# Decoder layer on eight cores: attention gates made on chip, w2 products moved to two early units, the values' bank moved, identity products removed

## The chip, the cores and the metric

One Trainium2 chip, one program on all 8 of its cores, each core with its own data. No core speaks to another. The time is device microseconds of the slowest core, from one launch; it was measured twice for the kernel before. One further execution was taken with the hardware profiler, and the page and the trace are those of its slowest core (core 3) unless another core is named.

## The reference, cut to what matters

Input x is 4 x 512 x 128 (float32), the context 4 x 77 x 128. Three residual blocks follow one another, each on layer-normed x:

```python
# 1. causal self attention, 16 heads of 8
R = |i - j|;  R_hat = (1 + exp(v_h)) / (1 + exp(v_h - w_h * R))
scores = relu(q @ k^T) * R_hat;  masked above the diagonal
x = x + softmax(scores / sqrt(8)) @ val @ Wo + bo
# 2. cross attention on the 77 context rows, one head of 128
x = x + softmax((LN(x) Wq^T + bq)(ctx Wk^T)^T / sqrt(128)) @ (ctx Wv^T + bv) @ Wo^T + bo
# 3. feed-forward part, experts assigned by position
a = LN(x) * s + b;  x_attn = a @ attn_w^T + attn_b + LN(x)
h = gelu(x_attn @ w1[e] + b1[e]);  eo = h @ w2[e] + b2[e]
x = x + gelu(eo @ next_w^T + next_b)
```

What the change is about: the factor R_hat depends only on the distance i - j and the head. The kernel calls 1 / (1 + exp(v - w R)), a sigmoid, the gate; the constant 1 + exp(v) is put into q. The product w2[e] @ next_w^T depends on no row of x, and the kernel computes it once (w2n) so that h meets it in one product ("next").

## The kernel before, in words

Cores 2b and 2b + 1 share batch b. Each owns two query tiles of 128 rows, A and B, such that both have the same amount of causal work. All engines run their own instruction list in the order in which it is written; semaphores hand work over. Nothing is planned at run time.

**Units.** Self attention is cut into 8 units (loop over u, UNITS). A unit is 4 heads, one per group of 32 partitions. Units 0 to 3 (is_ax) do the 4 x 4 heads on two key tiles, X and A; units 4 to 7 do the same heads on three key tiles for tile B. Every unit has the same steps:
- TensorE scores (L887 for units 0 to 3, L892 for 4 to 7) into banks 0 to 3. It waits until VectorE has gated the unit before (`gated`), as the banks are the same.
- VectorE gates (L613, L623): score times gate, with the row maximum, into zbuf, for 4 heads; then shifts (L636, L641): relu and minus the maximum. There are 3 zbufs.
- TensorE turns zbuf block by block (L911), adds the causal mask on the diagonal (L915), into banks 4 and 5 in turn.
- ScalarE takes Exp (L438) of each turned block of 128 x 512 into probT.
- TensorE multiplies by the values (L933, L938), ScalarE copies (L446), TensorE turns back (L946, L947, L950), ScalarE saves (L451, L455).
The order on TensorE is scores(u+1), values(u-1), turns(u), turn_context(u-1). ScalarE follows the same order with o_copy(u-1), Exp of unit u, ctx_save(u-1).

**Beside the units.** The A tile's remaining chain (context, cross attention, feed-forward) is laid by hand into units 5, 6 and 7 by the table A_AT and into B's tail by A_AFTER. B's own chain, the tail, follows unit 7: context (L673), bias_rows (L961), context_turn (L972), attn_out, norms, cross attention, fnorm_turn (L998), xattn (L1004, L1006), up (L1012), hidden (L485), next (L1022), act (L488), y (L782), store.

**Gates before.** The gate tile holds for each of 16 heads four blocks of 128 columns. ScalarE makes blocks 0 and 1 of units 0 and 1 itself (make_gate, L399, 8 sigmoids of 128 x 256, ACT_UNITS = 2), and GpSimd zeroes them above the diagonal (mask_gate, L327). All else comes through memory: ScalarE computes a strip of distances once (L392), VectorE masks it (L567, L573), SyncE writes it to strip_scratch (L265), waits, and reads it back as overlapping rows of 512 bytes by eight DMAs (read_gate, L272): four of 256 KB for units 2 and 3 (blocks 0 and 1), then four of 512 KB for blocks 2 and 3 of all heads. After these SyncE issues w2T (L281) and w1 (L282), 512 KB each. In gates(u) VectorE waits for gate_loaded[0] and [1] in units 2 and 3, and for gate_loaded[2] in units 4 and 5, gate_loaded[3] in 6 and 7.

**Other places that the change touches.** keep_warm (L816) multiplies the identity by itself into a bank that nobody reads: 9 products ahead of the context products, 2 and 2 around turn_rows(0), and 10 in the tail (WARM_BEFORE: 1, 1, 2, 2, 2, 2); each is two entries in the trace. w2n_products (L867) wait for the last gated unit and stand on each side of values(7); their copies (L502) stand in ScalarE's list after o_copy(7). Values are projected into bank 5 (L833), the side products (L851 to L858) go into bank 6. v_copy (L592) is ahead of all gates on VectorE. ScalarE reads the side products (L425 to L428), loads the table of Exp (L384), and only then comes the first Exp.

Of the kernel before, what the change touches and what calls it, by code (L numbers as in the profile page):

```python
# [23 lines left out]
WINDOWS = ((1, 0, 2, 3), (1, 0, 2, 1))  # L24
NWIN = len(WINDOWS[0])
WIN = 2 * P
STRIP = NWIN * WIN
# [8 lines left out]
def decoder_program(nc, rows, proj, small_in, side_in, row_in, w1_in, w2T_in, out, CL, H):  # L36
# [27 lines left out]

    def shifts_before(u):
        return 2 * u if is_ax(u) else 2 * G + R * (u - G)


    ACT_UNITS = 2

    WARM = {"start": 9, "turn": 2}

    with ExitStack() as ctx:
# [3 lines left out]
        def sem(name):  # L77
# [38 lines left out]
        strip_mask = sb("strip_mask", [P, STRIP_COLS])  # L116
        gate = sb("gate", [P, G, R, NWIN * P])
# [66 lines left out]
        v_negated, head_sigmoid, mask_ready, strip_sigmoid, strip_ready, strip_written = (  # L184
            sem(n) for n in ("v_negated", "head_sigmoid", "mask_ready", "strip_sigmoid", "strip_ready",
                             "strip_written"))
        gate_made, gate_masked = sem("gate_made"), sem("gate_masked")
# [26 lines left out]
        NORM_BANK, K_BANK, Q_BANK, V_BANK, SIDE_BANK, CONTEXT_BANK = (4, 5), (6, 4), 7, 5, 6, 0  # L214
# [24 lines left out]
        W2N_BANK = (0, 1)  # L239

        def up_half(t, k):
            half = slice(k * FF // 2, (k + 1) * FF // 2)
            return half, bank[:, UP_BANKS[t][k], half]

        WARM_BEFORE = {"xscore": (7, 1), "xprob_turn": (6, 1), "xout": (6, 2), "fnorm_turn": (7, 2),
                       "xattn": (7, 2), "up": (6, 2)}
# [10 lines left out]
        def _(sp):  # L257
# [4 lines left out]
            sp.dma_start(row_sb[:, :], row_in).then_inc(ld_row, 16)  # L262

# [5 lines left out]
            def read_gate(units, windows, k):  # L269

                for w in windows:
                    sp.dma_start(gate[:, units, :, w * P:(w + 1) * P],  # L272
                                 bass.AP(tensor=strip_dram.tensor, offset=units.start * R * STRIP + w * WIN,
                                         ap=[[1, P], [STRIP, (units.stop - units.start) * R], [1, P]])
                                 ).then_inc(gate_loaded[k], 16)

            read_gate(slice(ACT_UNITS, 3), (0, 1), 0)
            read_gate(slice(3, G), (0, 1), 1)
            read_gate(slice(0, 2), (2, 3), 2)
            read_gate(slice(2, G), (2, 3), 3)  # L280
            sp.dma_start(w2T[:, :], w2T_in).then_inc(ld_w2, 16)  # L281
# [7 lines left out]
        def _(pool):  # L289
# [34 lines left out]
            def mask_gate(u):  # L324

                pool.wait_ge(gate_made, R * (u + 1))
                pool.affine_select(out=gate[:, u, :, P:2 * P], in_=gate[:, u, :, P:2 * P], compare_op=ALU.is_ge,  # L327
                                   fill=0.0, base=1 - P, pattern=[[0, R], [1, P]], channel_multiplier=1
                                   ).then_inc(gate_masked, 1)
# [7 lines left out]

            mask_gate(0)
            mask_q(1)
            mask_gate(1)  # L340
            mask_q(2)
            mask_q(3)

# [34 lines left out]
        def _(act):  # L378
# [3 lines left out]
            def load_table(func):  # L382
# [10 lines left out]
                                 scale=small[:, SM_SW:SM_SW + 1]).then_inc(strip_sigmoid, 1)  # L393
# [20 lines left out]
            k_copy(0)  # L414
            act.wait_ge(q_psum, 1)
            act.wait_ge(q_first, 1)
            nc.scalar.copy(q_all[:, :], bank[:, Q_BANK, 0:3 * P]).then_inc(q_copied, 1)
            for r in range(R):
                make_gate(1, r)
            k_copy(1)  # L420

# [78 lines left out]
            def w2n_copy(t):  # L500
                act.wait_ge(w2n_psum, t + 1)
                nc.scalar.copy(w2n[:, t, :], bank[:, W2N_BANK[t], :]).then_inc(w2n_done, 1)  # L502

            for u in range(UNITS):
# [16 lines left out]
                if u >= 1:  # L521
                    ctx_save(u - 1)
                for name in a_tail(u, "end"):
# [3 lines left out]
            w2n_copy(0)  # L527
            w2n_copy(1)
# [8 lines left out]
        def _(dve):  # L537
# [25 lines left out]
            first_stats(0)  # L563
            dve.wait_ge(ld_small, 16)
            dve.tensor_scalar(neg_v[:, :], small[:, SM_V:SM_SV + 1], -1.0, None, ALU.mult).then_inc(v_negated, 1)
            first_stats(1)
            dve.tensor_scalar(strip_mask[:, :], dist, 0.0, None, ALU.is_ge)  # L567
# [4 lines left out]
            dve.wait_ge(strip_sigmoid, 1)  # L572
# [580 lines left out]
```

## Time and profile before

| what | us |
|---|---|
| two timed runs | 89.92 and 91.85, median 90.89 |
| the profiled execution, device time of the slowest core | 88.85 |
| its span on core 3, first to last instruction | 87.1 |
| spans of cores 0 to 7 | 86.3, 81.7, 80.2, 87.1, 80.3, 86.0, 82.1, 85.4 |
| mean granted TensorE clock of cores 0 to 7 | 0.822, 0.895, 0.915, 0.882, 0.936, 0.861, 0.917, 0.880 |
| busy on core 3 | PE 64.4, weight loads 48.6, VectorE 44.6, ScalarE 32.3, GpSimd 13.1 |

The device time of the profiled execution holds 1.75 us more than the span: what lies around the first and the last instruction. The granted clock has two levels, 1.0 (2.4 GHz) and 0.5 (1.2 GHz). Where a line names a releaser after an arrow, the engine stood idle until that one was done.

### The profile page before, as it was taken

What the parts mean: (1) busy time and instruction counts of PE and PEld (TensorE: products, weight loads), DVE (VectorE), ACT (ScalarE), POOL (GpSimd) and SP (SyncE); (2) the same over time, 40 slices, a digit from 0 to 9 for tenths busy, and PEclk for the clock granted to TensorE, in tenths of its full rate; (3) what the DMA queues carried; (4) which work ended last, traced back from release to release, by engine and by line L of the source; (5) the groups of instructions that cost most, each with busy time, mean ns of one, the idle gap of its engine ahead of it and who ended that gap; (6) DMA issues with size and microseconds to landing.
All of it is one profiled execution on the core that took longest, in us unless ns stands there. A gap on an engine that the chain in (4) does not pass through costs nothing.

```text
span 87.1 us, 1514 instructions; the slowest of 8 cores (80.2 to 87.1 us)
## 1 busy us (share of the span) xinstructions
PE 64.4 (74%) x538; PEld 48.6 (56%) x538; DVE 44.6 (51%) x198; ACT 32.3 (37%) x80; POOL 13.1 (15%) x32
## 2 busy tenths in 40 slices
PE   2977989667885193039996946956999985999970
PEld 2956757346662081023852732823988663789850
DVE  0339325999998000397529597499005354522100
ACT  2436548672660043000632642641454117401030
POOL 7245213940000000000020200040000020310000
PEclk9999999999999858955599999999579999555899
DMA  0962166977465689976775000000000000001001
GB/s 8 252 188 101 2 45 54 225 146 74 28 43 59 79 147 195 147 67 52 106 258 214 8 0 8 0 4 0 0 0 8 0 0 0 0 0 30 0 0 30
DMA packets 7871, 5.61 MB, mean 64 GB/s; under 512 B 308, under 2 KB 7476, under 8 KB 7864
## 3 DMA queue, kind: packets, MB, share of 16 engines
q1 hardware_dynamic: 7576, 5.30, 36.0%
q10 hardware_dynamic: 288, 0.22, 0.8%
q8 instruction: 4, 0.07, 0.3%
q14 instruction: 3, 0.02, 0.1%
HBM read 5.32 MB, written 0.20 MB: 63 GB/s over the span
## 4 chain that ended last, share of the span: by engine, by line
PE 39%; DMA 31%; DVE 13%; SPq 7%; ACT 3%; issue 3%; POOL 1%; ACTq 0%; DVEq 0%
DMA gate<-strip_scratch 24%; PE bank L911 10%; SPq L272 7%; DMA small<-in_small 5%; DVE zbuf L623 5%; PE bank L1022 4%; PE bank L961 3%; PE bank L816 3%; PE bank L892 3%; PE bank L867 2%; PE bank L938 2%; DMA strip_scratch<-strip_e 2%; PE bank L1012 1%; PE bank L933 1%; PE bank L988 1%
## 5 line engine op out<-in xcount | busy, mean ns | idle before, releaser
L911 PE MATMUL bank<-ident,zbuf 128*128 128x128 f32 x80 | 15.5, 335 | 0.9 <-DVE zbuf L636 0.5
L438 ACT ACTIVATE probT<-bank 128x512 f32<-128x512 f32 x20 | 11.9, 597 | 8.1 <-PE bank L911 5.3
L911 PEld LDWEIGHTS bank<-ident,zbuf 128*128 128x128 f32 x80 | 11.5, 170 | 4.3 <-issue 2.9
L623 DVE CUSTOM_DVE_ANT_0 zbuf<-bank,gate,m_xb 128x384 f32<-128x384 f32 x16 | 8.9, 615 | 8.8 <-DMA gate<-strip_scratch 8.3
L816 PE MATMUL bank<-ident 128*128 128x128 f32 x46 | 9.7, 364 | 1.7 <-POOL ident L295 1.7
L446 ACT COPY o_sb<-bank 128x256 f32<-128x256 f32 (+1 forms) x8 | 2.5, 319 | 19.9 <-PE bank L933 14.5
L816 PEld LDWEIGHTS bank<-ident 128*128 128x128 f32 x46 | 8.8, 275 | 1.7 <-POOL ident L295 1.7
L892 PE MATMUL bank<-kT,q_m 32*128 32x384 f32 x32 | 4.4, 629 | 5.3 <-DVE m_b L623 5.1
L613 DVE CUSTOM_DVE_ANT_0 zbuf<-bank,gate 128x128 f32<-128x128 f32 x32 | 7.0, 284 | 0.0
L636 DVE SCALAR_TENSOR_TENSOR zbuf<-zbuf,m_ax 128x512 f32<-128x512 f32 x8 | 5.7, 756 | 0.1
L641 DVE TENSOR_SCALAR zbuf<-zbuf,m_b 128x384 f32<-128x384 f32 x16 | 5.6, 413 | 0.0
L933 PE MATMUL bank<-probT,v_all 128*9 128x128 f32 x64 | 3.3, 323 | 2.7 <-issue 2.7
L892 PEld LDWEIGHTS bank<-kT,q_m 32*128 32x128 f32 x32 | 1.5, 213 | 6.2 <-DVE m_b L623 5.5
L356 POOL TENSOR_TENSOR part_a<-ctx_ax,factor 128x144 f32<-128x144 f32 x1 | 0.6, 612 | 26.5 <-ACT ctx_ax L451 26.5
L384 ACT ACT_TABLE_LOAD x3 | 3.8, 1283 | 1.7 <-PEq L1140 1.7
L887 PE MATMUL bank<-kT,q_m 32*128 32x128 f32 x64 | 2.9, 294 | 2.1 <-DVE m_ax L613 1.1
L399 ACT ACTIVATE gate<-range_ax,neg_v,small 128x256 f32<-128x256 f32 x8 | 4.2, 591 | 0.0
L933 PEld LDWEIGHTS bank<-probT,v_all 128*9 128x9 f32 x64 | 1.5, 97 | 4.9 <-issue 4.5
L664 DVE SCALAR_TENSOR_TENSOR part_x<-ctx_ax,small,factor 128x144 f32<-128x144 f32 x2 | 0.7, 368 | 6.5 <-ACT factor L498 4.3
L887 PEld LDWEIGHTS bank<-kT,q_m 32*128 32x128 f32 x64 | 2.3, 185 | 3.1 <-issue 2.4
L938 PE MATMUL bank<-probT,v_all 128*9 128x128 f32 x96 | 3.4, 273 | 0.7 <-ACT ctx_b L455 0.7
L367 POOL TENSOR_TENSOR t_rstd<-t_rstd,mhalf 128x1 f32<-128x1 f32 x4 | 2.1, 552 | 11.2 <-DVE t_rstd L693 11.2
(166 smaller groups left out, 107.8 us busy)
## 6 DMA issues: line engine op xcount, KB each, us to landing
gate<-strip_scratch SPq DMA_DIRECT2D x4, 512.0 KB, 20.3
gate<-strip_scratch SPq DMA_DIRECT2D x4, 256.0 KB, 9.0
w2T<-in_w2T SPq DMA_DIRECT2D x1, 512.0 KB, 13.5
w<-in_w SPq DMA_DIRECT2D x1, 512.0 KB, 12.6
side<-in_side SPq DMA_DIRECT2D x1, 384.0 KB, 6.1
wproj<-in_proj SPq DMA_DIRECT2D x1, 192.0 KB, 4.3
side<-in_side SPq DMA_DIRECT2D x1, 170.0 KB, 5.0
res<-in_rows ACTq DMA_DIRECT2D x1, 128.0 KB, 3.0
```

Source lines behind the costliest of these rows:

```text
L272: sp.dma_start(gate[:, units, :, w * P:(w + 1) * P], bass.AP(tensor=strip_dram.tensor, offset=units.start * R * STRIP + w * WIN, ap=[[1, P ...
L438: nc.scalar.activation(probT[:, u % 2, k * 512:(k + 1) * 512], bank_of_turn(n), ACT.Exp).then_inc(exped, 1)
L613: last = dve.tensor_tensor_reduce(zbuf[:, u % ZBUFS, z:z + P], bank[:, r, k * P:(k + 1) * P], gate[:, u, r, ABOVE[k]][:, ::-1], 1.0, 0.0, ...
L623: last = dve.tensor_tensor_reduce(zbuf[:, u % ZBUFS, r * 3 * P:(r + 1) * 3 * P], bank[:, r, 0:3 * P], gate[:, i, r, P:4 * P][:, ::-1], 1.0 ...
L636: dve.scalar_tensor_tensor(out=z, in0=z, scalar=0.0, in1=top, op0=ALU.max, op1=ALU.subtract).then_inc(shifted, 1)
L641: dve.tensor_scalar(z, z, 0.0, m_b[:, r, u - G:u - G + 1], ALU.max, ALU.subtract).then_inc(shifted, 1)
L816: mm(bank[:, b, 0:P], ident[:, :], ident[:, :], start=True, stop=True)
L887: last = mm(bank[:, r, k * P:(k + 1) * P], q_m[rows_of[r], i, k * P:(k + 1) * P], kT[rows_of[r], k * P:(k + 1) * P], start=True, stop=True)
L892: last = mm(bank[:, r, 0:3 * P], q_m[rows_of[r], i, 2 * P:3 * P], kT[rows_of[r], P:4 * P], start=True, stop=True)
L911: last = mm(bank_of_turn(n)[:, r * P:(r + 1) * P], zbuf[:, u % ZBUFS, at:at + P], ident[:, :], start=(r == 0), stop=(r == R - 1 and not di ...
L933: last = mm(bank[32 * r:32 * r + VW, O_BANK, k * P:(k + 1) * P], v_all[:, slot, G * r + i, :], probT[:, u % 2, k * 512 + r * P:k * 512 + ( ...
L938: last = mm(bank[32 * r:32 * r + VW, O_BANK, 0:P], v_all[:, k + 1, G * r + i, :], probT[:, u % 2, k * 512 + r * P:k * 512 + (r + 1) * P], ...
```

## The change

The gates of units 2 and 3, blocks 0 and 1, are no longer read from memory. GpSimd computes their arguments (weigh_gate: four instructions of 128 x 256 a unit, range times w minus v), ScalarE takes one sigmoid of 128 x 1024 a unit (weighed_gate), and GpSimd masks all four units. ScalarE's own three gates of unit 1 move ahead of the copy of q, its fourth behind k_copy(1). The strip has two windows instead of four, and the mask on it goes. SyncE reads eight DMAs of 256 KB, one pair for each of units 4 to 7, and w2T is issued ahead of the strip's write. The w2n products stand at the ends of units 2 and 3, through bank 7 (TAIL_BANK), each followed by its copy on ScalarE. Values are projected into bank 6, the side products into bank 7, and v_copy stands behind unit 0's shifts. Every keep_warm product is gone.

```diff
-WINDOWS = ((1, 0, 2, 3), (1, 0, 2, 1))
-NWIN = len(WINDOWS[0])
+GATE_BLOCKS = 4
+STRIP_WINDOWS = ((2, 3), (2, 1))
 WIN = 2 * P
-STRIP = NWIN * WIN
+STRIP = 2 * WIN
...
+    def gates_before(u):
+        return sum(1 if k in WEIGHED_UNITS else R for k in range(u))
...
-    ACT_UNITS = 2
-    WARM = {"start": 9, "turn": 2}
+    WEIGHED_UNITS = (2, 3)
...
-        NORM_BANK, K_BANK, Q_BANK, V_BANK, SIDE_BANK, CONTEXT_BANK = (4, 5), (6, 4), 7, 5, 6, 0
+        NORM_BANK, K_BANK, Q_BANK, V_BANK, SIDE_BANK, CONTEXT_BANK = (4, 5), (6, 4), 7, 6, 7, 0
...
-        W2N_BANK = (0, 1)
+        W2N_UNITS = (2, 3)
...
-        WARM_BEFORE = {"xscore": (7, 1), "xprob_turn": (6, 1), "xout": (6, 2), "fnorm_turn": (7, 2),
-                       "xattn": (7, 2), "up": (6, 2)}
...
+            sp.dma_start(w2T[:, :], w2T_in).then_inc(ld_w2, 16)
...
-            def read_gate(units, windows, k):
-                for w in windows:
-                    sp.dma_start(gate[:, units, :, w * P:(w + 1) * P],
-                                 bass.AP(tensor=strip_dram.tensor, offset=units.start * R * STRIP + w * WIN,
-                                         ap=[[1, P], [STRIP, (units.stop - units.start) * R], [1, P]])
-                                 ).then_inc(gate_loaded[k], 16)
-            read_gate(slice(ACT_UNITS, 3), (0, 1), 0)
-            read_gate(slice(3, G), (0, 1), 1)
-            read_gate(slice(0, 2), (2, 3), 2)
-            read_gate(slice(2, G), (2, 3), 3)
-            sp.dma_start(w2T[:, :], w2T_in).then_inc(ld_w2, 16)
+            for i in range(G):
+                for w in range(2):
+                    sp.dma_start(gate[:, i, :, (2 + w) * P:(3 + w) * P],
+                                 bass.AP(tensor=strip_dram.tensor, offset=i * R * STRIP + w * WIN,
+                                         ap=[[1, P], [STRIP, R], [1, P]])).then_inc(gate_loaded[i], 16)
...
-                pool.wait_ge(gate_made, R * (u + 1))
+                pool.wait_ge(gate_made, gates_before(u + 1))
...
+            def weigh_gate(u):
+                pool.wait_ge(v_negated, 1)
+                for r in range(R):
+                    g = R * u + r
+                    pool.tensor_scalar(gate[:, u, r, 0:2 * P], range_ax[:, :], small[:, SM_W + g:SM_W + g + 1],
+                                       neg_v[:, g:g + 1], ALU.mult, ALU.add).then_inc(gate_weighed, 1)
             mask_gate(0)
             mask_q(1)
             mask_gate(1)
+            weigh_gate(2)
             mask_q(2)
+            weigh_gate(3)
             mask_q(3)
+            mask_gate(2)
+            mask_gate(3)
...
-                                 scale=small[:, SM_SW:SM_SW + 1]).then_inc(strip_sigmoid, 1)
+                                 scale=small[:, SM_SW:SM_SW + 1]).then_inc(strip_ready, 1)
...
             k_copy(0)
+            for r in range(3):
+                make_gate(1, r)
             act.wait_ge(q_psum, 1)
             act.wait_ge(q_first, 1)
             nc.scalar.copy(q_all[:, :], bank[:, Q_BANK, 0:3 * P]).then_inc(q_copied, 1)
-            for r in range(R):
-                make_gate(1, r)
             k_copy(1)
+            make_gate(1, 3)
+            def weighed_gate(u):
+                act.wait_ge(gate_weighed, R * (WEIGHED_UNITS.index(u) + 1))
+                nc.scalar.activation(gate[:, u, :, 0:2 * P], gate[:, u, :, 0:2 * P], ACT.Sigmoid
+                                     ).then_inc(gate_made, 1)
+            weighed_gate(2)
+            weighed_gate(3)
...
-                nc.scalar.copy(w2n[:, t, :], bank[:, W2N_BANK[t], :]).then_inc(w2n_done, 1)
+                nc.scalar.copy(w2n[:, t, :], bank[:, TAIL_BANK, :]).then_inc(w2n_done, 1)
...
+                if u in W2N_UNITS:
+                    w2n_copy(W2N_UNITS.index(u))
                 for name in a_tail(u, "end"):
                     stage(name, 0)
             factors("b")
             o_copy(UNITS - 1)
-            w2n_copy(0)
-            w2n_copy(1)
...
             first_stats(0)
+            first_stats(1)
             dve.wait_ge(ld_small, 16)
             dve.tensor_scalar(neg_v[:, :], small[:, SM_V:SM_SV + 1], -1.0, None, ALU.mult).then_inc(v_negated, 1)
-            first_stats(1)
...
-            dve.tensor_scalar(strip_mask[:, :], dist, 0.0, None, ALU.is_ge)
...
-            dve.wait_ge(strip_sigmoid, 1)
-            dve.tensor_tensor(strip_e[:, :], strip_e[:, :], strip_mask[:, :], ALU.mult).then_inc(strip_ready, 1)
...
+            def v_copy():
+                dve.wait_ge(v_psum, 1)
+                dve.tensor_copy(v_all[:, :, :, 0:HD], bank[:, V_BANK, :].rearrange("p (s h w) -> p s h w", h=H, w=HD)
+                                ).then_inc(v_copied, 1)
...
-                    if u >= ACT_UNITS:
-                        dve.wait_ge(gate_loaded[u - ACT_UNITS], 32)
                     dve.wait_ge(scored, u + 1)
                     for k in range(2):
-                        if u < ACT_UNITS and k == 0:
-                            dve.wait_ge(gate_made, R * (u + 1))
-                        if u < ACT_UNITS and k == 1:
+                        if k == 0:
+                            dve.wait_ge(gate_made, gates_before(u + 1))
+                        if k == 1:
...
-                    dve.wait_ge(gate_loaded[2 + i // 2], 32)
+                    dve.wait_ge(gate_loaded[i], 32)
...
+                if u == 0:
+                    v_copy()
...
-            def keep_warm(b, n):
-                for _ in range(n):
-                    mm(bank[:, b, 0:P], ident[:, :], ident[:, :], start=True, stop=True)
...
+                pe.wait_ge(k_copied, 1)
...
+                pe.wait_ge(q_copied, 1)
...
-                pe.wait_ge(gated, UNITS)
+                pe.wait_ge(side_ready, 1)
+                if t == 1:
+                    pe.wait_ge(w2n_done, 1)
                 for c in range(FC):
                     at = t * FF + c * P
-                    last = mm(bank[:, W2N_BANK[t], c * P:(c + 1) * P], w2T[:, at:at + P], mat["nwT"],
+                    last = mm(bank[:, TAIL_BANK, c * P:(c + 1) * P], w2T[:, at:at + P], mat["nwT"],
...
-                    pe.wait_ge(v_copied, 1)
+                    pe.wait_ge(normT_dve, 1)
...
-                    pe.wait_ge(side_ready, 1)
...
-                        pe.wait_ge(q_copied, 1)
+                        pe.wait_ge(w2n_done, 2)
...
-            keep_warm(3, WARM["start"])
             context_products()
-            keep_warm(3, WARM["turn"])
...
+                if u in W2N_UNITS:
+                    w2n_products(W2N_UNITS.index(u))
                 for name in a_tail(u, "end"):
                     stage(name, 0)
-            w2n_products(0)
             values(UNITS - 1)
-            w2n_products(1)
+            pe.wait_ge(gated, UNITS)
             turn_context(UNITS - 1)
             for k in range(2):
                 bias_rows(0, k)
             for name in STAGES:
-                if name in WARM_BEFORE:
...
-                    pe.wait_ge(w2n_done, 2)
```

## Rows read from the trace of the kernel before

**Rows 1.** The page: its first line and the granted TensorE clock in 40 slices.
```profile
span 87.1 us, 1514 instructions; the slowest of 8 cores (80.2 to 87.1 us)
...
PEclk9999999999999858955599999999579999555899
```

**Rows 2.** The chain that ended last: start us, us, what.
```profile
7.25 1.57 DMA strip_scratch<-strip_e
...
15.38 20.60 DMA gate<-strip_scratch
...
64.39 0.89 PE bank L867 x8
...
66.06 1.09 PE bank L867 x8
...
78.56 0.85 PE bank L816 x4
...
79.63 0.85 PE bank L816 x4
```

**Rows 3.** Timeline, VectorE from 27 us on: start us, us, what, idle before.
```profile
27.75 0.17 DVE L654 TENSOR_TENSOR below<-m_ax,top_a 128x16 f32<-128x16 f32 x1
...
36.21 0.62 DVE L623 CUSTOM_DVE_ANT_0 zbuf<-bank,gate,m_xb 128x384 f32<-128x384 f32 x1 [8.29 <-DMA gate<-strip_scratch]
...
44.88 0.37 DVE L664 SCALAR_TENSOR_TENSOR part_x<-ctx_ax,small,factor 128x144 f32<-128x144 f32 x1 [2.27 <-ACT ctx_ax L451]
...
66.11 0.47 DVE L676 TENSOR_TENSOR cnorm<-ctx_all,ctx_rec 128x24 f32<-128x24 f32 x4
...
67.44 0.18 DVE L673 RECIPROCAL ctx_rec<-bank 128x4 f32<-128x4 f32 x1 [0.86 <-PE bank L954]
```

**Rows 4.** Stretches: us, busy PE, PEld, DVE, ACT, POOL, granted clock, DMA, GB/s.
```profile
30.00:32.00 2.00, 1.92 (x15) 1.50 (x15) 0.00 (x0) 0.59 (x2) 0.00 (x0) 0.50 0.88 152
...
41.00:43.60 2.60, 2.60 (x16) 2.30 (x13) 1.62 (x6) 1.61 (x4) 0.00 (x0) 0.50 0.71 99
...
76.00:78.00 2.00, 2.00 (x10) 1.78 (x9) 0.69 (x2) 0.00 (x0) 0.52 (x2) 0.50 0.00 0
```

**Rows 5.** DMA issues of SyncE: count, KB each, median us from issue to landing.
```profile
gate<-strip_scratch SPq DMA_DIRECT2D x4, 512.0 KB, 20.3
gate<-strip_scratch SPq DMA_DIRECT2D x4, 256.0 KB, 9.0
w2T<-in_w2T SPq DMA_DIRECT2D x1, 512.0 KB, 13.5
```

**Rows 6.** Timeline, ScalarE from 12 to 19 us.
```profile
12.12 0.48 ACT L417 COPY q_all<-bank 128x384 f32<-128x384 f32 x1 [1.86 <-DVE q_m L589]
...
12.49 2.07 ACT L399 ACTIVATE gate<-range_ax,neg_v,small 128x256 f32<-128x256 f32 x4
...
16.66 1.28 ACT L384 ACT_TABLE_LOAD   x1
...
18.18 0.60 ACT L438 ACTIVATE probT<-bank 128x512 f32<-128x512 f32 x1
```

**Rows 7.** Timeline, TensorE: the first identity products, and four entries later.
```profile
1.69 4.21 PE L816 MATMUL bank<-ident 128*128 128x128 f32 x18 [1.69 <-POOL ident L295]
...
7.22 0.65 PE L816 MATMUL bank<-ident 128*128 128x128 f32 x4
```

**Rows 8.** Groups of GpSimd by shape: busy us, mean ns of one, idle before.
```profile
L335 POOL TENSOR_SCALAR q_m<-q_all,mask_c 128x384 f32<-128x384 f32 x3 | 1.7, 586 | 2.4 <-ACT q_all L417 2.4
...
L327 POOL TENSOR_SCALAR_AFFINE_SELECT gate<-gate 128x512 f32<-128x512 f32 x2 | 1.3, 640 | 3.0 <-ACT gate L399 3.0
...
L348 POOL TENSOR_SCALAR awT_s<-side 128x128 f32<-128x128 f32 x1 | 0.8, 804 | 0.0
```

**Rows 9.** Timeline, VectorE: the two shifts of unit 0, and of unit 1.
```profile
16.39 1.84 DVE L636 SCALAR_TENSOR_TENSOR zbuf<-zbuf,m_ax 128x512 f32<-128x512 f32 x2
...
19.95 1.29 DVE L636 SCALAR_TENSOR_TENSOR zbuf<-zbuf,m_ax 128x512 f32<-128x512 f32 x2
```

More of the change, by code:

```diff
@@ L115, in decoder_program @@
         strip_e = sb("strip_e", [P, STRIP_COLS])
-        strip_mask = sb("strip_mask", [P, STRIP_COLS])
-        gate = sb("gate", [P, G, R, NWIN * P])
+        gate = sb("gate", [P, G, R, GATE_BLOCKS * P])
         zbuf = sb("zbuf", [P, ZBUFS, 3 * R * P])
@@ L183, in decoder_program @@
             sem(n) for n in ("ident_zero", "ident_ready", "consts_ready", "range_ready", "causal_ready"))
[L184 to L187, printed above, removed]
+        v_negated, head_sigmoid, mask_ready, strip_ready, strip_written = (
+            sem(n) for n in ("v_negated", "head_sigmoid", "mask_ready", "strip_ready", "strip_written"))
+        gate_weighed, gate_made, gate_masked = sem("gate_weighed"), sem("gate_made"), sem("gate_masked")
         gate_loaded = [sem(f"gate_loaded{k}") for k in range(4)]
@@ L590, in _ @@
                               ).then_inc(q_first, 1)
-            dve.wait_ge(v_psum, 1)
-            dve.tensor_copy(v_all[:, :, :, 0:HD], bank[:, V_BANK, :].rearrange("p (s h w) -> p s h w", h=H, w=HD)
-                            ).then_inc(v_copied, 1)
+            def v_copy():
+                dve.wait_ge(v_psum, 1)
+                dve.tensor_copy(v_all[:, :, :, 0:HD], bank[:, V_BANK, :].rearrange("p (s h w) -> p s h w", h=H, w=HD)
+                                ).then_inc(v_copied, 1)
             ABOVE = {0: slice(0, P), 1: slice(P, 2 * P)}
@@ L848, in side_products @@
                 pe.wait_ge(consts_ready, 1)
-                pe.wait_ge(k_copied, 1)
+                pe.wait_ge(q_copied, 1)
                 b = bank[:, SIDE_BANK, :]
@@ L1024, in stage @@
                 last.then_inc(done[name][t], 1)
-            keep_warm(3, WARM["start"])
             context_products()
-            keep_warm(3, WARM["turn"])
             turn_rows(0)
-            keep_warm(3, WARM["turn"])
             pe.wait_ge(ld_proj, 16)
@@ L1072, in _ @@
             for name in STAGES:
-                if name in WARM_BEFORE:
-                    keep_warm(*WARM_BEFORE[name])
                 stage(name, 1)
                 if name == "xout":
-                    pe.wait_ge(w2n_done, 2)
                     for k in range(2):
@@ L1120 @@
         experts = [(b * QT + own[t]) % E for t in ("A", "B")]
-        dist = _np.concatenate([P * w + steps for w in WINDOWS[kind]]).astype(_np.float32)
+        dist = _np.concatenate([P * w + steps for w in STRIP_WINDOWS[kind]]).astype(_np.float32)
         small = _np.concatenate(
```

## The prediction, made before the changed kernel was run

> **What bounds the kernel now.** I read the page first: span 87.1, and a granted clock that falls to its lower level four times [rows 1]. Then the chain: one step holds 20.60 of the 87.1 us, a gate read issued at 15.38 that lands at 35.98 [rows 2]. The timeline of VectorE shows what it holds up: the small work after unit 3 ends at 27.92, and unit 4's first gate starts at 36.21, after 8.29 us of idleness that ends with that DMA [rows 3]. I call this start T. Before T the kernel waits for memory; behind T it runs through units 4 to 7 and B's tail, where no DMA is waited for. TensorE stood idle in that wait and came back at 0.50: 30 to 32 and 41 to 43.6 us are at the lower level [rows 4]. So the change is priced as three pieces: where T comes to lie, T to the end without w2n and identity products, and what the clock does.
>
> **T: the DMA side.** The reads before T shrink from 3 MB to the 0.5 MB of unit 4's pair. They start when the strip is written, at 8.82 before [rows 2]. VectorE's masking leaves the path (about 0.8 us earlier), but w2T now stands in the same queue ahead of the write. Bounds for w2T: nothing if the queue is idle, 13.5 us as it took behind the reads [rows 5]. I take 512 KB at the 152 GB/s of a busy stretch [rows 4], 3.4 us. Reads start at about 11.5. A 256 KB read took 9.0, a 512 KB one 20.3 behind others [rows 5], so unit 4's pair lands between 20.5 and 32; I take 21. The other three pairs follow while units 4 to 6 have not begun, w1 behind them is needed only in the tail. Eight gate DMAs are issued before and after, and SyncE has nothing else to do, so the issues cost nothing. w2T is needed at 28 and lands before 17.
>
> **T: the engines' side.** This takes the DMA's place. ScalarE works in order, and the first Exp now stands behind both wide sigmoids, which stand behind GpSimd. Before, ScalarE copied q at 12.12, made unit 1's four gates in 2.07, and the first Exp came at 18.18 [rows 6]. After:
> - The front. The layer norm's second half moves ahead (0.7 us earlier), but without identity products TensorE starts cold: the first 18 entries took 4.21, 234 ns each, four later ones 0.65, 162 ns each with the pipe's tail in it [rows 7]. About 3 us of front products at half the rate cost 1 to 2 us, partly in waits. I take the copy of q at 12.3; between 11.5 and 13.5.
> - Steps under 0.5 us without a group of their own (copies of k, of the side products, turn_context) are read off the same timeline. ScalarE copies q (0.48) and k (0.4), makes unit 1's last gate (0.52): 13.7. GpSimd masks unit 1 (0.64) [rows 8]: 14.4.
> - GpSimd's weigh_gate is not in the trace. Below: half of a 128 x 512 select, 0.32. Above: 0.80, the 128 x 128 multiply that ran beside VectorE [rows 8]. Nearest: 128 x 384 of the same operation, 0.586; for 256 columns I take 0.45. Eight are 3.6, and one mask_q between them 0.59: 18.6. VectorE shares a path with it: unit 0's two shifts took 1.84 while GpSimd was busy, unit 1's 1.29 without [rows 9]; I add 0.4 for GpSimd's part of such blocking: 19.0.
> - The sigmoid of 128 x 1024: above 2.07 (four of 256), below 0.60 (one of 512) [rows 6]; I take 1.0. The first hides beside GpSimd, the second ends at 20.0. Four copies of the side products (0.25 each less overlap, 0.8), the table (1.28) and its probe (0.2): first Exp at 22.3, against 18.18. This is +4.1, with ends +2.3 (0.32 each, sigmoids 0.60, no blocking) and +8 (0.80 each, sigmoids 2.07).
> - VectorE is then ahead and TensorE with ScalarE sets the pace: two Exps 1.25, values(0) 0.6, unit 1's turns with the mask 1.1, turn_context 0.3, scores(3) 0.75: 26.3. Then values(1) 0.6, turns 1.1, turn_context 0.4, w2n(0) 1.0: 29.4, scores(4) 0.95. VectorE's unit 3 gates end at 28.2, so w2n(0) delays scores(4) by 1.0 here. T = 30.5, against 36.21: **-5.7**. The DMA's 21 is not late.
>
> The masks of units 2 and 3 on GpSimd (0.64 each) end near 20.5, ahead of their use; the residual and bias work behind them is needed after 37. v_copy (0.7) moves off the path of unit 0's gates into VectorE's slack; if that slack is gone it costs 0.7. The bank moves only exchange waits on copies that are done by then (k and q copied before 13.3, values' products after). The waits of context_turn for both w2n copies (about 33.5) are met before 37. All at nothing.
>
> A rule of the Trainium skill speaks against the new GpSimd work: in "SBUF — State Buffer", Who interferes with whom, a VectorE instruction with two SBUF inputs contends with a GpSimd one that reads SBUF, and the later one fully blocks. The two shift rows agree. By the rule as written each of four shifts could hold GpSimd for its whole time, 2.6 us in place of my 0.4, and T would be 32.7.
>
> **T to the end.**
> - w2n(1) (1.0) stands in the way of scores(5) by about 0.9, but T to the context stage was 8.67 (36.21 to 44.88) [rows 3] with most of TensorE's work at 0.50. At full rate I count from T: scores(5) at 3.1, values(3) 4.9 with scores, turns up to 6.7 with the wait for the first Exp's bank, last Exp 7.05 to 7.1 and save: 7.35. **-1.3**; 0 if the clock is low here too.
> - The w2n products are on the chain with 0.89 and 1.09 [rows 2]. Beside the first runs unit 7's last Exp (0.60), which values(7) waits for: 0.3 is gained. Beside the second only a copy of 0.27: 0.7. But VectorE's early context ends at 66.58 and its next step started at 67.44 [rows 3]: at most 0.86 comes free. **-0.8**.
> - Of the tail's identity products, two groups of four entries are on the chain at the low clock, 0.85 each [rows 2]; the first goes whole, of the second the copy of fnormT (0.3) is next late: 0.6. Others fill waits; 0.1 more. **-1.55**.
> - The clock in the tail. TensorE ran at 0.50 from 76 to 78 though it was busy for all of it [rows 4], so identity products did not prevent that. Fewer products may bring the fall earlier and put off the return. A low level over the whole tail costs at most its products once more, some 3.5 us; none costs 0. **+1.0**.
> - The other cores start up to 1.2 us apart, and the slowest sets the time: **+0.4**.
>
> "TensorE: Matmul & The Clock Gate", What's actually happening, in the Trainium skill: throttled is the default, and activity releases it. The slow first products agree. By that rule alone the removal of every idle filler is a loss at both ends, the rival below.
>
> **Sum.** -5.7 - 1.3 - 0.8 - 1.55 + 1.0 + 0.4 = -7.95 on the profiled execution's 88.85: 80.9. The median of the runs shown, 90.89, is 2.3% above it, so I scale: **82.8**.
>
> **Rivals.**
> - GpSimd sets T. For it: ScalarE's order, and the blocking row. Against: 0.586 for 384 columns. At 0.80 each and 2.6 us of blocking, T is 35.5 at worst, middle 33.5: 83.9, scaled 85.8. Chance 0.17.
> - The clock takes back a part: low through the front and unit 1 (+2) and the whole tail (+3.5 in place of 1.0): 85.4, scaled 87.3. For it: the four falls [rows 1]. Against: units 0 to 3 keep TensorE nearly full. Chance 0.10.
> - The reads stay late because w2T (13.5) is ahead: T 35, as before; 85.4, scaled 87.4. Against: w2T's time was taken among 3 MB of small rows. Chance 0.04.
> - Slower than before: the clock stays low from the first product on. Units 0 to 3 go from 3.0 us each to more than 4 (+5), the front +1, the loss of the -1.3, products on the chain of units 5 to 7 once more (about +6) and the tail (+2.5 above mine): 80.9 + 15.8 = 96.7, scaled 98.9. It decides once some 60% of it comes true. Against: full level was held from 12 us on with real work. Chance 0.03.
> - The forecast, 0.63, its own range 80.3 to 85.0; 0.03 for better.
>
> **Range and chances.** 79.6 to 87.2 leaves out about 0.15. A measurement of this kernel tells about 2% from no change. Faster by over 2% (below 89.1): 0.63 + 0.03 + 0.17 + 0.09 + 0.02 = 0.94 less 0.01 for what I overlooked, 0.93. Within 2%: 0.04. Slower: 0.03.
>
> **What would show it.** Right: unit 4's first gate at 30 to 31.5, released by scores and no DMA; the first Exp near 22, behind the table load, which follows a wide sigmoid that waited for GpSimd; T to L664 near 7.4; no w2n product behind unit 7. Wrong: T above 33 or released by a DMA; weigh_gate above 0.7; a first Exp below 20; a clock at 0.50 through units 1 to 3 or from unit 7 to the end; end minus T above 50.9 (87.1 - 36.2).

## The result: no faster, and the profile after

The changed kernel takes 88.94 us (median of 43 runs, 88.18 to 89.4); beside it the kernel before took 89.88 (42 runs, 87.33 to 93.7). In some executions cores of one die run at a lower granted clock than the others, as cores 0 and 1 do in the profiled one (means of 0.757 and 0.755 against 0.811 to 0.853) and are left out of what is read from it; the ratios here and below compare undisturbed runs alone, and where too few were at hand, medians and ranges of all runs stand. The ratio is 1.010, 95% interval 1.006 to 1.015, about 1% slower, while the medians of all runs lie 1% the other way: the kernel before scatters over 6.4 us, and which of its runs are counted decides the sign. What holds either way is that the change is worth less than 2%, which I had called no change and given a chance of 0.04, and that the time is some 6 us above my 82.8 and outside my range of 79.6 to 87.2. I read core 3 here too; its span is 86.2.

The page of the changed kernel, core 3: its first line and the granted clock in 40 slices.
```profile
span 86.2 us, 1433 instructions; the slowest of 8 cores (84.2 to 88.6 us)
...
PEclk9999999999855599999999999975985555555555
```
Two things stand out against [rows 1]. A low stretch lies from 22.9 to 29.8 us, earlier than any on this core before, and the last ten slices are low without a break.

The timeline of the same core, GpSimd, ScalarE and VectorE, from 14 to 35 us.
```profile
14.69 3.11 POOL L333 TENSOR_SCALAR gate<-range_ax,small,neg_v 128x256 f32<-128x256 f32 x4
15.33 1.58 DVE L646 SCALAR_TENSOR_TENSOR zbuf<-zbuf,m_ax 128x512 f32<-128x512 f32 x2
...
17.78 0.57 POOL L325 TENSOR_SCALAR q_m<-q_all,mask_c 128x384 f32<-128x384 f32 x1
17.82 1.06 ACT L428 ACTIVATE gate<-gate 128x1024 f32<-128x1024 f32 x1 [3.84 <-POOL gate L333]
18.34 3.10 POOL L333 TENSOR_SCALAR gate<-range_ax,small,neg_v 128x256 f32<-128x256 f32 x4
19.23 1.33 DVE L646 SCALAR_TENSOR_TENSOR zbuf<-zbuf,m_ax 128x512 f32<-128x512 f32 x2
...
21.48 1.06 ACT L428 ACTIVATE gate<-gate 128x1024 f32<-128x1024 f32 x1 [2.59 <-POOL gate L333]
23.18 1.28 ACT L386 ACT_TABLE_LOAD   x1
...
24.59 1.05 ACT L450 ACTIVATE probT<-bank 128x512 f32<-128x512 f32 x2
...
25.69 1.04 PE L942 MATMUL bank<-probT,v_all 128*9 128x128 f32 x16 [5.62 <-ACT probT L450]
...
34.25 0.62 DVE L633 CUSTOM_DVE_ANT_0 zbuf<-bank,gate,m_xb 128x384 f32<-128x384 f32 x1
```
Unit 4 starts (T) at 34.25, and no DMA stands behind it; before it was 36.21 [rows 3]. Over cores 2 to 7 T is 34.0 to 34.8, where over all eight it was 30.0 to 36.2. The road there is the one I had traced, but longer: GpSimd's groups of four take 3.1 each, ScalarE waits 3.84 and 2.59 for them, the first Exp comes at 24.59 in place of 18.18 [rows 6], and TensorE idles 5.62 in front of values(0).

All instructions of that GpSimd line, core 3: ns min/median/max.
```profile
L333 POOL TENSOR_SCALAR gate<-range_ax,small,neg_v x8: 548/550/1502, 14.7 to 20.9; 128x256 f32<-128x256 f32 x8
```
It is not a slow instruction: six take 0.55, and one in each group takes 1.50. These two begin at 15.8 and 19.4, inside VectorE's pairs of shifts, which run from 15.33 and from 19.23.

Stretches of the same core (columns as in rows 4).
```profile
20.00:23.00 3.00, 0.07 (x4) 0.00 (x0) 1.77 (x12) 1.52 (x5) 3.00 (x5) 0.99 0.85 167
23.00:26.00 3.00, 0.31 (x8) 0.26 (x12) 2.12 (x8) 2.61 (x6) 2.39 (x4) 0.50 0.91 234
26.00:29.50 3.50, 3.50 (x31) 2.44 (x23) 0.00 (x0) 1.37 (x3) 0.00 (x0) 0.50 0.11 46
...
60.00:63.00 3.00, 1.78 (x31) 1.04 (x29) 1.33 (x7) 1.12 (x5) 0.00 (x0) 0.92 0.01 3
63.00:66.00 3.00, 3.00 (x12) 2.00 (x12) 0.67 (x3) 0.00 (x0) 0.00 (x0) 0.65 0.00 0
...
78.00:81.00 3.00, 2.46 (x11) 1.97 (x11) 0.35 (x1) 0.47 (x2) 0.00 (x0) 0.50 0.08 22
```
TensorE was almost idle from 20 to 26, and the work of unit 1 behind that ran at 0.50. From 63.9 on the clock is at 0.50 to the end.

The tail, from B's last context reciprocal to the end of the last y_out, on core 3: the changed kernel, and last the kernel before.
```profile
63.31 0.18 DVE L683 RECIPROCAL ctx_rec<-bank 128x4 f32<-128x4 f32 x1 [0.36 <-PE bank L963]
...
83.95 0.29 DVE L792 TENSOR_TENSOR y_out<-act_out,res 128x128 f32<-128x128 f32 x1 [5.26 <-ACT act_out L500]
...
84.84 0.29 DVE L782 TENSOR_TENSOR y_out<-act_out,res 128x128 f32<-128x128 f32 x1 [3.12 <-ACT act_out L488]
```
I call this step the tail here. It takes 20.9 us; before, from 67.44 [rows 3] to 85.13, it was 17.7. Over the cores it went from 16.0 to 17.7 up to 18.9 to 21.1. So what I expected is lost in two places. T is 3.75 us later than forecast (34.25 against 30.5). From the context stage to the last y_out core 3 took 42.95, where my terms gave 38.9 (40.25 before, less 1.35): 4 us more, nearly all of it in the tail.

### The profile page after: what moved, and what is told of

Read it like the earlier page. It is cut to its first block, busy times and chain, and to the rows that moved or that the text cites. A ratio compares the mean times of both kernels' runs of the same rounds, so it can differ in the third digit from the quotient of the medians.

```text
span 88.6 us, 1433 instructions; the slowest of 8 cores (84.2 to 88.6 us)
## 1 busy us (share of the span) xinstructions
PE 65.2 (74%) x492; PEld 47.8 (54%) x492; DVE 44.5 (50%) x196; ACT 34.0 (38%) x82; POOL 20.4 (23%) x42
## 4 chain that ended last, share of the span: by engine, by line
PE 58%; ACT 10%; POOL 9%; DVE 9%; issue 5%; DMA 5%; SPq 1%; DVEq 0%; POOLq 0%; ACTq 0%
PE bank L921 13%; POOL gate L333 7%; DMA side<-in_side 5%; PE bank L1031 5%; PE bank L970 4%; PE bank L1021 4%; PE bank L942 4%; PE bank L902 3%; ACT probT L450 3%; DVE zbuf L633 2%; PE bank L947 2%; PE bank L877 2%; PE bank L925 2%; ACT L386 1%; PE bank L1015 1%
## 5 line engine op out<-in xcount | busy, mean ns | idle before, releaser
L921 PE MATMUL bank<-ident,zbuf 128*128 128x128 f32 x80 | 15.0, 332 | 0.5 <-DVE zbuf L651 0.3
L450 ACT ACTIVATE probT<-bank 128x512 f32<-128x512 f32 x20 | 11.8, 594 | 7.4 <-PE bank L921 5.2
L942 PE MATMUL bank<-probT,v_all 128*9 128x128 f32 x64 | 3.4, 347 | 5.1 <-ACT probT L450 5.1
L333 POOL TENSOR_SCALAR gate<-range_ax,small,neg_v 128x256 f32<-128x256 f32 x8 | 6.2, 788 | 0.0
L942 PEld LDWEIGHTS bank<-probT,v_all 128*9 128x9 f32 x64 | 1.6, 104 | 6.9 <-ACT probT L450 5.3
L848 PE MATMUL bank<-side 128*128 128x77 f32 x2 | 0.7, 442 | 6.2 <-DMA side<-in_side 6.2
L369 POOL TENSOR_TENSOR t_rstd<-t_rstd,mhalf 128x1 f32<-128x1 f32 x4 | 2.1, 553 | 13.1 <-DVE t_rstd L703 13.1
L363 POOL TENSOR_TENSOR t_rstd<-t_rstd,mhalf 128x1 f32<-128x1 f32 x2 | 1.1, 552 | 17.4 <-DVE t_rstd L703 17.4
L947 PE MATMUL bank<-probT,v_all 128*9 128x128 f32 x96 | 3.9, 304 | 1.5 <-ACT ctx_b L467 1.5
L428 ACT ACTIVATE gate<-gate 128x1024 f32<-128x1024 f32 x2 | 2.1, 1057 | 6.4 <-POOL gate L333 6.4
L897 PE MATMUL bank<-kT,q_m 32*128 32x128 f32 x64 | 3.9, 375 | 0.8 <-DVE m_ax L623 0.8
L947 PEld LDWEIGHTS bank<-probT,v_all 128*9 128x9 f32 x96 | 2.5, 97 | 3.6 <-ACT probT L450 2.9
L1021 PE MATMUL bank<-xat,w 128*128 128x128 f32 x16 | 4.0, 429 | 0.5 <-DVE xat L788 0.5
```

The costliest lines, as they stand in the source:

```text
L333: pool.tensor_scalar(gate[:, u, r, 0:2 * P], range_ax[:, :], small[:, SM_W + g:SM_W + g + 1], neg_v[:, g:g + 1], ALU.mult, ALU.add).then_i ...
L450: nc.scalar.activation(probT[:, u % 2, k * 512:(k + 1) * 512], bank_of_turn(n), ACT.Exp).then_inc(exped, 1)
L921: last = mm(bank_of_turn(n)[:, r * P:(r + 1) * P], zbuf[:, u % ZBUFS, at:at + P], ident[:, :], start=(r == 0), stop=(r == R - 1 and not di ...
L942: last = mm(bank[32 * r:32 * r + VW, O_BANK, k * P:(k + 1) * P], v_all[:, slot, G * r + i, :], probT[:, u % 2, k * 512 + r * P:k * 512 + ( ...
L947: last = mm(bank[32 * r:32 * r + VW, O_BANK, 0:P], v_all[:, k + 1, G * r + i, :], probT[:, u % 2, k * 512 + r * P:k * 512 + (r + 1) * P], ...
L1021: last = mm(b, w1[:, t * FF + c * P:t * FF + (c + 1) * P], xat[:, t, :], start=False, stop=(c == FC - 1), skip_group_check=True)
```

## The experiments

Each run is also given by T and the tail, as read on all eight cores of its profile. Its time is to be held against the changed kernel's 88.94 (88.18 to 89.4); a ratio is to the kernel before, which was run beside it.

**1. The tail's identity products put back.**
```diff
+                if name in WARM_BEFORE:
+                    keep_warm(*WARM_BEFORE[name])
                 stage(name, 1)
```


> The changed kernel with the ten identity products of the tail put back, nothing else. In its trace the step from B's first context reciprocal (63.31 on core 3) to the last y_out took 20.9 us, against 17.7 before, at the lower clock from 64 us on. Theory 1 (the tail's loss is the filler that went): the clock stays at its upper level until about 70 again, the tail falls to 17.5 to 18.5, and the time is 2.0 to 3.0 us below the changed kernel's 88.9, some 86.4. Theory 2 (the loss is the w2n products, sixteen full entries that stood right behind unit 7 and kept TensorE busy there): the clock still falls at 64, the identity products then cost their own 2 us at the lower level, and the time is 89 to 91.


Measured: 87.52 (86.85 to 88.0), tail 15.4 to 20.4 (median 19.1), T 34.2 to 35.7. The clock still fell at 63 to 66 on all cores, but came back at 68 to 81. This lies between the two theories: the identity products give 1.4 us, less than theory 1 wanted, and do not prevent the fall.

**2. The w2n products back behind unit 7, no identity products.**
```diff
-                if u in W2N_UNITS:
-                    w2n_products(W2N_UNITS.index(u))
...
+            w2n_products(0)
             values(UNITS - 1)
-            pe.wait_ge(gated, UNITS)
+            w2n_products(1)
```


> The changed kernel with the w2n products and their copies back behind unit 7, as in the kernel before, and no identity products. Theory 1 (filler): the clock still falls in the tail, a little later, at 67 to 70; the products cost 0.8 in the chain again, units 2 and 3 become 0.5 to 1 shorter; time within 1 us of 88.9. Theory 2 (w2n products keep the clock up): upper level until 70 or later, tail from the first reciprocal 18 to 19 us, time 86.5 to 87.5.


Measured: 86.50 (86.37 to 86.92), ratio to before 0.985 (0.975 to 0.994), tail 18.0 to 18.9, T 33.2 to 35.6. Stretches of core 3:
```profile
62.00:65.00 3.00, 2.84 (x19) 2.21 (x18) 0.99 (x5) 0.59 (x1) 0.00 (x0) 1.00 0.00 0
65.00:68.00 3.00, 1.27 (x8) 0.74 (x6) 1.40 (x7) 0.74 (x4) 0.55 (x1) 1.00 0.00 0
68.00:71.00 3.00, 2.51 (x7) 1.93 (x8) 1.49 (x7) 1.99 (x4) 0.52 (x2) 0.71 0.02 5
71.00:74.00 3.00, 3.00 (x14) 2.70 (x12) 0.69 (x2) 0.25 (x1) 0.54 (x2) 0.50 0.00 0
```
With the products there, the upper level lasts until 69.2, 6.8 us behind the reciprocal at 62.46, where in the changed kernel it had gone 0.6 us behind it. Theory 2 holds: the w2n products held the clock, and moving them cost 2.4 us. The sixteen entries that I booked as 2 us on the chain kept the next 6 us at the upper level. On all eight cores the fall came at 69.0 to 72.6; in the changed kernel it came at 63.7 to 65.3 on cores 3 to 7.

**3. All gates on ScalarE.** GpSimd's weigh_gate and the two wide sigmoids are replaced by eight more of make_gate.
```diff
-            weighed_gate(2)
-            weighed_gate(3)
+            for u in (2, 3):
+                for r in range(R):
+                    make_gate(u, r)
```


> The changed kernel with GpSimd's eight weigh instructions and the two wide sigmoids replaced by eight more sigmoids of 128x256 on ScalarE from the distances themselves; same result, same masks. Theory G (unit 4 starts at 34.3 because GpSimd's instruction takes 0.775 us and the first Exp waits for it until 24.3 to 25.3): the sixteen sigmoids end at 17.8, the first Exp comes at 20 to 20.5, TensorE's wait in front of values(0) shrinks from 5 us to under 1, so that the clock does not fall at 22.5, and unit 4 starts at 29 to 30.5; time 4 to 4.5 us below 88.9, 84.5 to 85. Rival (the low clock from the cold start and units 2 and 3 with w2n set unit 4's start): it stays above 32, time above 86.5.


Measured: 82.84 (81.7 to 83.59), ratio 0.942 (0.908 to 0.975); the time is 1.7 us below the expected 84.5. T 27.7 to 28.7, a little earlier than expected; the low stretch in front of T is gone on every core. Tail 18.5 to 20.9, as in the changed kernel. Timeline of core 3:
```profile
18.55 1.28 ACT L376 ACT_TABLE_LOAD   x1
19.95 1.05 ACT L435 ACTIVATE probT<-bank 128x512 f32<-128x512 f32 x2
...
21.05 0.63 PE L927 MATMUL bank<-probT,v_all 128*9 128x128 f32 x16 [0.32 <-ACT probT L435]
```
The first Exp is 4.6 us earlier and TensorE waits 0.32 for it, not 5.62. So GpSimd's part of the gates set T.

**4. TensorE's wait filled.** 20 identity products in front of values(0).
```diff
+                if u == 1:
+                    pe.wait_ge(v_copied, 1)
+                    keep_warm(6, 20)
                 if u >= 1:
                     values(u - 1)
```


> The changed kernel with 20 identity products (into the output bank, read by nobody) in TensorE's wait between scores(2) and values(0), where it idled from 19.9 to 25.4 us. It leaves the first Exp where it is, at 24.3 to 25.3. It prices the fall of the clock alone. Theory: the lower level from 22.5 to 29.5 goes, units 0 to 2 run at the upper one, gates of unit 3 start at 28.8 to 29.3 in place of 30.5, unit 4 at 32.8 to 33.4 in place of 34.3: time 1.0 to 1.5 us below 88.9. Rival (Exp and the order, not the clock, pace these units): unit 4 stays at 34 or later and the time within 0.4 of 88.9.


Measured: 86.97 (86.66 to 87.11) in four runs, 2.0 below the changed kernel and more than the 1.5 expected at most; the ratio, 0.988 (0.966 to 1.011), doesn't tell it from before. T 32.0 to 33.5, tail 17.0 to 21.1, and no low stretch ahead of 48 on any core. Timeline of core 3, the first Exp and T:
```profile
24.86 1.05 ACT L450 ACTIVATE probT<-bank 128x512 f32<-128x512 f32 x2
...
32.77 0.62 DVE L633 CUSTOM_DVE_ANT_0 zbuf<-bank,gate,m_xb 128x384 f32<-128x384 f32 x1 [0.15 <-DVEq L800]
```
They are 7.91 apart, against 9.66 in the changed kernel. So of the lost T, 1.75 us are the clock that fell in the wait.

**5. Both repairs: all gates on ScalarE, w2n behind unit 7.**

> All sixteen gates on ScalarE (as in a_act_gates, 82.8 us) and the w2n products back behind unit 7 (as in a_w2n_tail). If the two losses are independent, both gains are seen: unit 4 at 27.2 to 28, tail 18.9 on every core with the clock low only from 6 us behind the first reciprocal on, in place of 18.5 to 20.9; slowest core some 1.5 to 2 us shorter, 80.8 to 81.5. If the clock's fall in the tail moves with the earlier end of the units, so that the products meet another phase, the tail stays at 20 and the time at 82.5.


Measured: 80.91 (79.81 to 81.61), T 27.7 to 30.4, tail 17.1 to 19.0. The gains nearly add: 8.0 below the changed kernel, where the two alone gave 6.1 and 2.4. On cores 1 and 5 the clock fell at 22.9 and 22.3 for 3.4 us, and T was 30.4 and 29.7 there.

**6. The same with the tail's identity products.**

> act_w2n with the ten identity products of the tail as well, so that the tail is that of the kernel before. Theory 1 (the products give back more clock than they cost in place): tail 17.4 to 17.7 as in the kernel before, 1.2 below act_w2n, time 79.5 to 80.5. Rival (they cost about what they give): within 0.5 of act_w2n.


Measured: 79.02 (78.08 to 80.42), T 27.3 to 28.9, tail 14.4 to 17.7. Stretches of core 3:
```profile
56.00:59.00 3.00, 2.84 (x20) 2.21 (x19) 0.82 (x4) 0.69 (x2) 0.00 (x0) 1.00 0.00 0
...
65.00:68.00 3.00, 3.00 (x14) 2.78 (x14) 0.96 (x3) 0.28 (x1) 0.75 (x2) 0.50 0.00 0
68.00:71.00 3.00, 3.00 (x17) 3.00 (x16) 0.66 (x3) 0.00 (x0) 0.00 (x0) 0.53 0.07 22
71.00:74.00 3.00, 2.39 (x18) 1.96 (x17) 0.26 (x1) 1.05 (x3) 0.00 (x0) 1.00 0.00 0
```
The clock falls here too, at 64, but returns at 71 for the last products, where in experiment 2 it stayed down to the end. The medians differ by 1.9 us for ten products, more than the 1.2 of theory 1; the ranges of the two runs overlap, so the direction is theory 1's and the size is rough.

**7. The change's gates, queue order and banks alone**, w2n and all identity products as before.

> The change's gates, queue order and banks alone: w2n products and all identity products, of the start too, as in the kernel before. My account of the loss says: unit 4 starts at 33.5 to 34.5 for GpSimd's 0.775 us instructions and the clock that falls in TensorE's wait for the first Exp, against 36.2 on the slow core of before; the tail is 17.7 again. Time 84.8 to 86.0, 3 to 4 below the changed kernel. If the identity products at the start matter for the front, the first Exp comes earlier than 24; I expect it at 24 to 25, since GpSimd sets it.


Measured: 84.47 (84.03 to 85.69), ratio 0.945 (0.936 to 0.954), T 32.4 to 35.4, tail 16.0 to 17.7, first Exp 23.0 to 25.4, a little below the 84.8 to 86.0 expected. This part of the change alone is 5% faster than the kernel before, and the two others take it back: 4.5 us, against 2.4 for the w2n products (experiment 2) and 1.4 to 1.9 for the identity products of the tail.

**8. The kernel before without identity products.**
```diff
-            keep_warm(3, WARM["start"])
...
-                if name in WARM_BEFORE:
-                    keep_warm(*WARM_BEFORE[name])
```


> The kernel before without any identity product, nothing else changed. The front gets colder but unit 4 waits for its DMA, so its start stays at 30 to 36. The tail should be that of a_w2n_tail, 18.9 in place of 17.4 to 17.7, with the clock low from 6 us behind the first reciprocal to the end. Theory (the filler pays for itself): 1 to 1.5 us slower than before, ratio 1.01 to 1.017. Rival (my prediction's term: 1.55 us of products on the chain go, 1.0 comes back by the clock): ratio 0.99 to 1.0.


Measured: 89.44 (88.73 to 91.19) against 89.31 (88.37 to 93.26). The tail was 17.1 to 18.9 against 16.0 to 17.7, about a microsecond longer as expected, and unit 0's gates 14.9 to 17.1 against 13.6 to 15.8. The time does not show it; T there scatters by 6 us with the gate reads, on which the identity products have no hold. What they are worth in that kernel stays open.

**9. GpSimd's eight instructions moved ahead, into its idle time.**
```diff
+            weigh_gate(2)
             mask_gate(0)
+            weigh_gate(3)
             mask_q(1)
             mask_gate(1)
-            weigh_gate(2)
             mask_q(2)
-            weigh_gate(3)
             mask_q(3)
```


> The changed kernel with GpSimd's eight weigh instructions moved ahead, into its idle time before q is there (four ahead of mask_gate(0), four behind it); same instructions, nothing else. In the changed kernel one of each four took 1.50 us and the others 0.55, and the long one began inside VectorE's two shifts. Theory B (VectorE's shifts hold GpSimd, and its place in the order makes ScalarE wait): all eight take 0.55 but for one that may meet VectorE's norm instructions, they end by 12, both wide sigmoids run from 13.7 to 15.8, the first Exp comes at 18.8 to 19.8 in place of 24.6, unit 4 starts at 27.5 to 29, and the time is about that of a_act_gates, 82 to 83. Rival (the instruction itself takes 0.775 on average wherever it stands): they end at 14.5, first Exp 21 or later, time above 84.


Measured: 81.64 (81.39 to 82.32), ratio 0.923 (0.911 to 0.935), first Exp 18.4 to 20.2, T 27.2 to 29.2. Core 3, the same line as above:
```profile
L333 POOL TENSOR_SCALAR gate<-range_ax,small,neg_v x8: 545/554/597, 6.7 to 11.5; 128x256 f32<-128x256 f32 x8
```
None is held now; over all cores the longest takes 0.66. The time is a little below the 82 expected. An order of seven calls is worth 7.3 us of the changed kernel's 88.9. Not all of that is the blocking: on core 3 the first Exp comes 5.6 us earlier (24.59 to 19.01), of which 1.9 are the two held instructions; the rest is that the eight, 0.53 each, now run while GpSimd waited for q. T comes 6.2 earlier (34.25 to 28.07), with no low stretch ahead of it on any core.

**10. Experiment 9 with the tail of the kernel before.**

> a_early with the w2n products behind unit 7 and the tail's identity products, as in act_w2n_warm (79.0 us, first Exp 19.8, unit 4 at 27.4). If both halves of my account hold, this is within 1 us of act_w2n_warm: first Exp 18.8 to 19.8, unit 4 at 26.5 to 28, tail 17.4, time 78.3 to 79.5.


Measured: 79.02 (78.81 to 79.46), ratio 0.892 (0.883 to 0.900), T 27.9 to 29.5, tail 16.0 to 17.7. T came later than I wrote; the time holds. It has the median of experiment 6, which is the lowest of the study, and scatters over 0.65 us where that one scatters over 2.3; and it keeps the change's way of making the gates.

**11. The w2n products beside units 2 and 3, all else as in 6.**

> act_w2n_warm with the w2n products in units 2 and 3, as the change has them: the price of that part alone where the tail has its identity products. Theory (the products behind unit 7 hold the clock, and beside units 2 and 3 they stand in front of scores): unit 4 0.3 to 0.5 later, tail 18.5 to 20 in place of 17.4, time 80.5 to 82. Rival (my prediction: 0.8 us comes off the chain): 78.2 to 78.8.


Measured: 81.09 (80.17 to 82.04) against 79.02 (78.08 to 80.42) of experiment 6, T 27.6 to 29.4, tail 14.5 to 19.1, on most cores shorter than the 18.5 to 20 expected. The part that was to take work off the chain costs 2.1 us by the medians with identity products in the tail, as it cost 2.4 without; the two ranges overlap a little, so the size is rough.

**12. The start's identity products on top of 6.**

> act_w2n_warm with the thirteen identity products of the start as well, so that only gates, queue order and banks differ from the kernel before. They price the cold start: front products of 9 to 13 us at the upper level, scores(0) 0.5 us shorter; the first Exp hangs on ScalarE's sigmoids, whose order waits for the copy of q, so it comes 0.5 to 1.2 earlier (in gates_only gates of unit 0 started at 12.0 to 12.5 on five cores, against 13.3 to 14.1). Time 78.0 to 78.8. Rival (ScalarE hides the front): within 0.3 of 79.0.


Measured: 79.59 (78.68 to 81.42), no gain; neither theory's time came out exactly, the rival's was nearer. Unit 0's gates began at 11.8 to 12.4 on six cores, over a microsecond earlier, and the first Exp on them at 18.2 to 18.9. But on cores 2, 4 and 5 the clock fell at 20 to 21.5 and T was 27.6 to 29.7, against 26.4 to 26.7 on the four cores without a fall and with the early start: the earlier front met a longer wait.

## Why the prediction was wrong, by its own steps

- **The bound before, and that its DMA leaves the path: right.** No core waited for a gate read. w2T in front cost little: the strip's write took 4.3 us in place of 1.6 [rows 2], but it was issued 1.7 earlier, so the reads began at 9.8 (I had 11.5); w2T landed 6.6 us from its issue, where I had 3.4. One count was off without effect: unit 4 waited for six of the eight reads before, 2 MB, not for all 3 MB.
- **T = 30.5: the step that failed first.** T was 34.25. GpSimd's instruction was mis-sized, 0.45 against 0.53 from start to start: 0.6 us on eight. The term for its blocking was the larger miss: I took 0.4 us, it was 2 x 0.95 = 1.9, from 1.50 against 0.55. The two shift rows that I had [rows 9] show VectorE's side of it, 0.55; GpSimd's own side I halved by feel. That makes the first Exp 2.3 late (24.59 against 22.3), with 0.3 from the front, less 0.1 elsewhere. The rest, 1.5 from Exp to T, is the clock: I counted units 0 to 2 at the upper level though my own timeline left TensorE idle from about 20 to 23.5. Experiment 4 gives it 1.75. The loss of clock in this wait stood only in a rival, not in the sum.
- The rule of "SBUF — State Buffer", Who interferes with whom, in the Trainium skill (two SBUF inputs of VectorE against a reading GpSimd instruction, the later one fully blocked), which I let stand beside my sum as 32.7, was nearer with its 2.6 us than the 0.4 in the sum; 1.9 came. The trace agrees with the rule by 1.50 against 0.55, and experiment 9 by 0.66 at most away from the shifts.
- **T to the context stage, 7.35: right**, and a little better, 7.04 (34.25 to 41.29).
- **w2n out of the tail, -0.8: the sign was wrong.** I priced the two rows as chain time and took the clock as a term that the identity products alone touch. From context to the reciprocal 0.5 was gained, and 2 to 2.4 were lost behind it (experiments 2 and 11). Even the gain was only moved: with the products behind unit 7 the stretch from T to the reciprocal is 29.11 on core 3, with them in units 2 and 3 it is 29.06, as T to the context stage then takes 7.04 in place of 6.70.
- **Identity products out of the tail, -1.55, and +1.0 for the clock.** The removal costs 1.4 to 1.9 net (experiments 1 and 6), where my two terms together make a gain of 0.55. "A low level over the whole tail costs 3.5" was about the size that came. The tail grew by 3.24 (20.93 against 17.69) though products had left it. I gave that size a chance of 0.10 and put 1.0 into the sum.
- **What decides the tail is open in part.** The w2n products and the identity products shorten it on the slowest cores, and these set the time. With the w2n products behind unit 7 and no identity products no tail is longer than 19.0 (experiments 2 and 5). Without either, core 2 of the changed kernel still had 18.9, four cores of experiment 3 had 18.5 to 18.7 and two of experiment 4 had 17.0 and 17.1, beside others of up to 21.1 with the same instructions. The clock fell later or came back there. Why it did on these cores no run shows.
- **The rivals.** "GpSimd sets T" (83.9, scaled 85.8) and "the clock takes back a part" (85.4, scaled 87.3) both came true. I gave 0.17 and 0.10 and treated them as apart, though the first makes TensorE wait and so brings the second's low stretch on. Together they reach 80.9 + 3.0 + 4.5 = 88.4, no change against the profiled 88.85. That this meets the measured time is luck in part: they put 5.0 on T (3.0 and 2.0), where 3.75 came, and 2.5 on the tail, where 4 came.
- **Scaling to 90.89.** The kernel before has a median of 89.88 in 42 runs; the two runs shown were high by a microsecond. The scaling brought the forecast 1.9 nearer to what came, which is luck too: unscaled it misses by 8.0.
- **The signs of being wrong.** T above 33, a mean above 0.7 for weigh_gate (0.79), a clock at 0.50 up to the end, and the end more than 50.9 behind T (51.95): these came. No DMA released T, and the first Exp was not early.

## What to carry to other kernels

Work that seems to be only in the way may hold TensorE's clock: before moving it off the tail, look at what the engine has left to do there, and price that at both levels. When a chain is rebuilt over a slower engine, place its instructions by who shares the path with them at that moment; moved into idle time before the data was there, the same eight instructions were worth 7 us. And two rivals of which one brings on the other belong in one case.

## What the runs showed of the hardware that was not expected

- One GpSimd instruction of 128 x 256 took 1.50 us in place of 0.55 while two VectorE instructions with both inputs in SBUF ran; the pairs of those took 1.58 and 1.33, against 1.29 alone.
- At the lower level a fully busy TensorE does not always come back: 3.00 of 3.00 us busy from 71 to 74 in experiment 2, and the clock still 0.50 from there to the end. "TensorE: Matmul & The Clock Gate", What's actually happening, in the Trainium skill, says that activity releases the throttle. In experiment 6 the clock did come back, at 71 behind busy stretches; what tells the two cases apart these rows do not show.
- Identity products at the start are felt at unit 0's gates, over a microsecond on most cores in experiment 12, and not in the time: on three cores the clock fell in the longer wait behind them.
